# Attention in a four-stage transformer kernel: two heads side by side in TensorE's rows, with slopes and maxima as small products of their own

## The chip, the cores and the metric

The kernel is one program on one core of a Trainium2 chip. The metric is the device time of one execution in microseconds (us). The kernel before takes 2921.82 us, the median of three runs (2916.65 to 2928.54).

## The reference, cut to what matters

The input is 8 sequences of 512 tokens, 256 wide. Four layers follow each other, each after a layer norm and each added to its input: attention "a" (16 heads of 16, causal, with a slope per head), a mixture of experts, attention "b" (16 heads, low-rank keys and values, scores multiplied by a decay), and the same mixture of experts again. The change concerns the two attentions alone:

```
# a
scores = einsum('bhid,bhjd->bhij', q, k) / 4 - |j - i| * slope[h]
scores = where(j <= i, scores, -inf);  out = softmax(scores) @ v @ o_w
# b
k_rec, v_rec = (latent_kv @ W_up_k), (latent_kv @ W_up_v)
scores = einsum('bhqd,bhkd->bhqk', qh, k_rec) / 16 * exp(-0.01 * |t - t'|)
out = softmax(scores) @ v_rec @ W_o
```

## The kernel before

The program runs five phases one after the other: attention a, the first mixture of experts, attention b, the second, and a last sum. `attention` (from L92) is written once, and `decayed` selects b. What follows holds for both.

A batch (one sequence) is a round, and a round has four groups of four heads. For a group, queries and keys lie in stacks: `qst` and `kst` (L213, L214), tiles with the contraction in the rows, four heads and 512 positions in the columns. Each number is split in a high and a low part, so that 16 dimensions take 64 rows: 32 rows for the first pair of parts and 32 for the second. In b there are two forms of the query stack (`qst0` for keys before the query, `qst1` for keys after it), each with a factor of the decay in it. Below the 64 rows stand the small terms (`ROWS`, L123): in a the slopes (rows 64 and 65) and the maxima (rows 96 and 97), with rows of ones opposite; in b the decay and the maxima (rows 96 to 103). The rest of rows 64 to 95 is zero.

Three kinds of product use the stacks:

- The first pass (`pass1`, L537) makes the scores of one head and 128 queries, 128 rows by up to 512 columns, in one of three PSUM banks (a ring); VectorE takes the row maximum from there (`maximum`, L849) and frees the bank. In a the block of queries `qb` needs 128, 256, 384 or 512 columns, in b always 512. `pass1` runs two groups ahead. Maxima are transposed (`transpose_max`), split by ScalarE and VectorE, sent through DRAM and written as rows of the query stack (`load_max`).
- The second pass (`scores`, L554) makes transposed scores of a block of 128 keys, for a pair of heads at a time, in one of two double banks, with slopes or decay and minus the maximum in the same product (98 rows in a, 104 in b), and adds a mask by one bf16 product per head (L567). ScalarE takes the exponential (L745). Its widths are 512, 384, 256 and 128 columns in equal shares.
- `weigh` (L570) multiplies by the values, four heads in four strips of 32 columns of the array (a stationary of 128 rows by 32 columns each), over the same widths.

A step is one key block (and form): `scores` for two pairs of heads, four tiles (a) or two (b) of `pass1`, at some steps a stage of the next or the last batch (projections, transposes, layer norm), then `weigh` of the step before. A group of a has 4 steps and one of b 8, so a has 128 steps in all and b 256. The order is fixed by the loops of `round_` (L660), the same on every engine; semaphores hold the engines together. Before the first round, two groups (32 tiles) go through `pass1` by themselves.

The SyncE queue issues, in order: the stores of the split halves (`store_halves`), the loads of a group's stacks (`load_stack`, L388: 4 DMAs in a and 6 in b, of 32 rows by four heads by 512 each), and the way of the maxima. At the start ScalarE fills the lower rows of the query stacks with zeros (L701) and VectorE those of the key stacks (L909).

Of the kernel before, what the change touches and what calls it, by code (L numbers as in the profile page):

```python
# [19 lines left out]
F32 = mybir.dt.float32  # L20
# [8 lines left out]
P = 128  # L29
# [62 lines left out]
def attention(nc, sem, decayed, x_res, ident, identb, maskb, w_dram, tab, qk_dram, m_dram,  # L92
# [30 lines left out]
    ROWS = 104 if decayed else 98  # L123
# [4 lines left out]
    NMI = forms  # L128
# [72 lines left out]
    with ExitStack() as ctx:  # L201
# [20 lines left out]
        zero = sb("zero", [P, 1])  # L222
# [33 lines left out]
        fill_set = s("fill_set")  # L256
        q_filled = s("q_filled")
        k_filled = s("k_filled")
# [69 lines left out]
        TABS = 16 * G * (1 if decayed else 3)  # L328
# [4 lines left out]
        def _(sp):  # L333
# [21 lines left out]
            for g in range(G):  # L355
                if decayed:
                    sp.dma_start(kst[g][96:ROWS, :, :].bitcast(F32),
                                 tab["krow"].unsqueeze(1).broadcast_to([ROWS - 96, HG, L])).then_inc(tabs, 16)
                else:
                    if g == 0:  # L360

                        sp.wait_ge(q_filled, G)
                        sp.wait_ge(k_filled, 1)
                        sp.wait_ge(rows_out, 16 * len(tab["scratch"]))
                    sp.dma_start(kst[g][64:66, :, :].bitcast(F32),
                                 tab["alibi"][:, HG * g:HG * g + HG, :]).then_inc(tabs, 16)

                    for stack, row in ((qst[0][g], 64), (kst[g], 96)):
                        sp.dma_start(stack[row:row + 2, :, :].bitcast(F32),
                                     tab["ones"].unsqueeze(1).broadcast_to([2, HG, L])).then_inc(tabs, 16)  # L370
# [13 lines left out]
            def load_stack(n, r):  # L384

                g, n_ = r % G, n + r // G
                if g == 0:
                    for i in range(NHL):  # L388
                        wait_alone(sp, hl_out[i], 16 * stored(i, n_ + 1, 0))
                heads = slice(HG * g, HG * g + HG)  # L390
                wait_alone(sp, pv_done, ND * (G * n + r - G + 1))
                for d in range(2):
                    for f in range(forms):
                        sp.dma_start(qst[f][g][32 * d:32 * d + 32, :, :].bitcast(F32),
                                     qk_rows(f, n_)[heads, 0:2].rearrange("h r d t -> (r d) h t")
                                     ).then_inc(st_ready[g], 16)
                    sp.dma_start(kst[g][32 * d:32 * d + 32, :, :].bitcast(F32),
                                 qk_rows(forms, n_)[heads, d:d + 2].rearrange("h r d t -> (r d) h t")
                                 ).then_inc(st_ready[g], 16)

            def load_max(n, r):
# [97 lines left out]
        def _(pe):  # L499
# [36 lines left out]

            def pass1(ring, n, r, i):  # L537

                g, h, qb = r % G, i // TB, i % TB
                if i == 0:  # L540
                    pe.wait_ge(st_ready[g], 32 * (forms + 1) * (n + r // G + 1))
# [11 lines left out]
            def scores(n, g, d):  # L553
# [97 lines left out]
            pe.wait_ge(q_filled, G * forms)  # L651
            pe.wait_ge(k_filled, 1)
            pe.wait_ge(tabs, TABS)
            for i in range(HG * TB):
                pass1(ring_start, -1, 4, i)
            transpose_max(ring_start, -1, 4)
            for i in range(HG * TB):
                pass1(ring_start, -1, 5, i)

            def round_(n, kind):  # L660
                ring, (first, last, _) = rings[kind], kind
                for g in range(G):
                    for d in range(ND):
# [5 lines left out]
                        for r, i in tiles(g, d, last):  # L669
# [25 lines left out]
        def _(act):  # L695
            nc.scalar.nop().then_inc(p_ready, 2)
            act.wait_ge(fill_set, 1)
# [96 lines left out]
        def _(dve):  # L794
# [54 lines left out]
            def maximum(ring, n, r, i):  # L849

                wait_alone(dve, p1_mm, HG * TB * (G * n + r) + i + 1)
                h, qb = i // TB, i % TB
# [54 lines left out]
            nc.vector.memset(zero[:], 0.0).then_inc(fill_set, 1)  # L907
            for g in range(G):
                ms = nc.vector.memset(kst[g][64:96, :, :].bitcast(F32), 0.0)  # L909
            ms.then_inc(k_filled, 1)  # L910
# [888 lines left out]
```

## Time and profile before

| | us |
|---|---|
| median of 3 runs | 2921.82 |
| the profiled execution | 2922.86 |
| its span in the trace | 2921.2 |
| PE busy (share of the span) | 2345.9 (80%) |
| DVE busy | 1623.7 (56%) |
| ACT busy | 1201.5 (41%) |
| POOL busy | 920.1 (31%) |

PE is TensorE's matmuls and PEld its loads of the stationary operand. A matmul's row gives the start of the first of a group, how long the group lasted from that start to the last end, the line, the two operands with rows*columns of the stationary tile, and the shape of the moving one. Since matmuls are pipelined, the end of one lies behind the start of the next, and what one costs is read from start to start. The profiled execution is 1.0 us above the median, and its span is 1.7 us shorter than its time. Attention a runs from the start to about 590 us and attention b from about 1290 to 2190 us.

### The profile page before, as it was taken

The numbers are of one execution on the slowest core, as the hardware profiler recorded it, in microseconds if no ns is written. First come the engines' busy times: TensorE is split into PE (matmuls) and PEld (weight loads), VectorE is DVE, ScalarE is ACT, GpSimd is POOL, SyncE is SP. The second block draws the span as 40 slices with busy tenths as digits, with TensorE's granted clock in tenths as the row PEclk, the third lists the DMA queues.
The fourth block names the chain that finished last, engine by engine and source line by source line (L and its number), as shares of the span: only waits on it lengthen the run. The fifth ranks groups of instructions, "written<-read, shape, count | busy, mean of one in ns | idle before, by whom it ended". The sixth has DMA issues, their size and how long they took to land. (4 is left out here: it accounts for less than half of the span.)

```text
span 2921.2 us, 55293 instructions
## 1 busy us (share of the span) xinstructions
PE 2345.9 (80%) x15044; PEld 1621.6 (56%) x15045; DVE 1623.7 (56%) x5716; ACT 1201.5 (41%) x2439; POOL 920.1 (31%) x980
## 2 busy tenths in 40 slices
PE   5899999966664999954899999999986653999970
PEld 2455555534443999942455544555544332999970
DVE  4666666644552666653566656556625542666647
ACT  2333333420002666650455545545640000666650
POOL 0000000007774666630101011100005775566650
PEclk7999999986776999975899999999996766999995
DMA  6344343354335666657656656564407335666659
GB/s 186 82 98 103 96 99 99 93 159 173 126 137 193 192 190 188 186 161 168 140 128 131 135 129 134 120 144 108 93 20 259 126 124 187 189 189 188 189 171 370
DMA packets 266451, 438.33 MB, mean 150 GB/s; under 512 B 33880, under 2 KB 168936, under 8 KB 266296
## 3 DMA queue, kind: packets, MB, share of 16 engines
q1 hardware_dynamic: 199968, 288.73, 36.8%
q0 software_dynamic: 62112, 143.71, 16.4%
q10 hardware_dynamic: 4224, 4.19, 0.4%
q8 instruction: 60, 0.98, 0.2%
q14 instruction: 87, 0.71, 0.1%
HBM read 246.45 MB, written 190.14 MB: 149 GB/s over the span
## 5 line engine op out<-in xcount | busy, mean ns | idle before, releaser
L1489 POOL DMA_INDIRECT ys<-ey,eplace x448 | 432.7, 966 | 312.6 <-issue 191.8
L1520 PEld LDWEIGHTS ebg<-exT,ewup 128*128 128x128 f32 x3584 | 471.3, 192 | 32.3 <-DVE ewup L1591 7.5
L745 ACT ACTIVATE pt_b<-s_b,sfac_b 128x512 f32<-128x512 f32 (+3 forms) x512 | 379.5, 791 | 266.5 <-PE s_b L567 265.2
L1520 PE MATMUL ebg<-exT,ewup 128*128 128x128 f32 x3584 | 476.4, 276 | 3.8 <-DVE ehT L1598 3.4
L857 DVE CUSTOM_DVE_ANT_0 r_b<-r_b,dwin_b 128x512 f32<-128x512 f32 x512 | 343.9, 716 | 243.1 <-PE r_b L544 227.0
L1105 POOL DMA_INDIRECT xs<-rxn,idx x384 | 372.1, 969 | 170.2 <-issue 113.4
L1591 DVE COPY ewup<-w_exp 128x512 f32 x448 | 191.8, 429 | 333.4 <-PE ebg L1520 225.8
L857 DVE CUSTOM_DVE_ANT_0 r_a<-r_a,cwin_a 128x128 f32<-128x128 f32 (+3 forms) x512 | 238.4, 518 | 153.2 <-PE r_a L544 130.3
L564 PE MATMUL s_b<-qst_b,kst_b 104*128 104x128 f32 (+3 forms) x1024 | 280.6, 368 | 9.4 <-DMA qst_b<-m 5.2
L1528 PE MATMUL eby<-w_exp,ehT 128*128 x896 | 267.5, 381 | 0.8 <-ACT ey L1565 0.8
L745 ACT ACTIVATE pt_a<-s_a 128x1024 f32<-128x1024 f32 (+3 forms) x256 | 169.6, 702 | 235.3 <-PE s_a L567 235.2
L1565 ACT ACTIVATE ey<-eby,ext 128x256 f32<-128x256 f32 x448 | 212.4, 474 | 77.6 <-PE eby L1528 74.7
L564 PEld LDWEIGHTS s_b<-qst_b,kst_b 104*128 104x128 f32 x1024 | 157.0, 193 | 154.0 <-issue 87.5
L1511 PE MATMUL ebx<-ident,ext 128*128 128x128 f32 x896 | 172.5, 275 | 85.4 <-DMA ext<-xs 85.4
L544 PE MATMUL r_b<-kst_b,qst_b 96*128 96x512 f32 x512 | 197.1, 466 | 28.8 <-DMA kst_b<-qk 26.2
L1556 ACT COPY exT<-ebx 128x256 f32<-128x256 f32 x448 | 167.0, 373 | 85.9 <-PE ebx L1511 85.5
L583 PE MATMUL o_b<-pt_b,v_b 128*32 128x512 f32 (+3 forms) x2048 | 198.5, 460 | 1.7 <-ACT pt_b L745 1.2
L544 PE MATMUL r_a<-kst_a,qst_a 96*128 96x128 f32 (+3 forms) x512 | 156.8, 391 | 49.1 <-DVE mcol_a L857 32.1
L1560 ACT ACTIVATE eth<-ebg 128x128 f32<-128x128 f32 x448 | 124.4, 278 | 149.8 <-PE ebg L1520 148.8
L1511 PEld LDWEIGHTS ebx<-ident,ext 128*128 128x128 f32 x896 | 113.8, 143 | 86.4 <-DMA ext<-xs 86.4
L1152 PE MATMUL rx<-ident,rxn 128*128 128x128 f32 x128 | 31.4, 427 | 160.8 <-DVE rxn L1240 160.8
L461 POOL COPY v_b<-v_all_b 128x256 f32<-128x256 f32 x32 | 17.0, 569 | 434.1 <-PE o_b L583 434.1
(211 smaller groups left out, 3462.8 us busy)
## 6 DMA issues: line engine op xcount, KB each, us to landing
ext<-xs SPq DMA_DIRECT2D x448, 160.0 KB
qst_b<-qk SPq DMA_DIRECT2D x128, 256.0 KB, 6.6
part<-ys SPq DMA_DIRECT2D x8, 3072.0 KB
x_res<-ys POOLq DMA_DIRECT2D x42, 512.0 KB, 6.8
qst_a<-qk SPq DMA_DIRECT2D x64, 256.0 KB, 4.7
kst_a<-qk SPq DMA_DIRECT2D x64, 256.0 KB, 5.2
w_exp<-in_gu SPq DMA_DIRECT2D x4, 4096.0 KB
qk<-hi_b SPq DMA_DIRECT2D x64, 256.0 KB
```

Source lines behind the costliest of these rows:

```text
L544: nc.tensor.matmul(bank[:, 0:cols], qst[0][g][0:96, h, qb * P:(qb + 1) * P], kst[g][0:96, h, 0:cols], start=True, stop=True).then_inc(p1_m ...
L564: nc.tensor.matmul(sbank[pair][:, hh, q0:q1], kst[g][:, h, kb * P:(kb + 1) * P], qst[f][g][:, h, q0:q1], start=True, stop=False)
L583: mm = nc.tensor.matmul(obank[32 * h:32 * h + 32, q0:q1], v[:, kb, at:at + 32], pt[d % 2][h // 2][:, h % 2, q0:q1], start=d == 0, stop=d = ...
L745: nc.scalar.activation(pt[d % 2][pair][:, :, q0:q1], sbank[pair][:, :, q0:q1], ACT.Exp, scale=sfac[:, f, kb:kb + 1] if decayed else 1.0).t ...
L857: nc.vector.tensor_tensor_reduce(out=bank[:, 0:cols], in0=bank[:, 0:cols], in1=other, scale=1.0, scalar=LOW, op0=ALU.mult if decayed else ...
L1105: nc.gpsimd.indirect_dma_start(xs_dram, bass.IndirectOffsetOnAxis(ap=idx[p][:, i, k:k + 1], axis=0), xn[p][:, i, :], None).then_inc(sent[p ...
L1489: nc.gpsimd.indirect_dma_start(ys_dram, bass.IndirectOffsetOnAxis(ap=at, axis=0), y[q % NB][:], None).then_inc(y_out[q % NB], 16)
L1511: mm = nc.tensor.transpose(bx[q % 2][:, c, :], xt[q % NX][:, c * P:(c + 1) * P], ident[:])
L1520: mm = nc.tensor.matmul(bg[q % 2][:, half, :], wup[q % 2][:, (2 * c + half) * FI:(2 * c + half + 1) * FI], xT[q % 2][:, c, :], start=c == ...
L1528: nc.tensor.matmul(by[q % 2][:, :], hT[q % NH][:], w_exp[:, bass.ds(w + DC * 2 * FI, D)], start=True, stop=True).then_inc(y_mm, 1)
L1565: nc.scalar.activation(y[q % NB][:], by[q % 2][:], ACT.Copy, scale=xt[q % NX][:, bass.ds(column, 1)]).then_inc(y_ready, 1)
L1591: nc.vector.tensor_copy(wup[q % 2][:], w_exp[:, bass.ds(w, DC * 2 * FI)]).then_inc(wup_ready, 1)
```

## The change

The stacks become 128 rows by two pairs of heads by 512: the even head of a pair has rows 0 to 63, the odd one rows 64 to 127, and nothing but the 64 rows of parts is in them. The small terms move to stacks of their own: `qrow` (per group) and `krow`, 18 rows in a (two rows of slopes for each of 8 heads and two of maxima; `own` holds ones in the rows of the head's own slopes and zeros elsewhere) and 4 rows in b, at rows 0 and 64. Each product of before becomes a full product of 64 rows and a small one of 16 (slopes in a's first pass), 18 or 4 rows (slopes or decay, and maxima, in the second pass) that add up in the same bank; in b's first pass only the full product is left. The tiles of `pass1` come in pairs, the same block of queries for the two heads of a pair, and both banks are taken before the first product.

```diff
-        qst = [[sb(f"qst{f}_{g}", [ROWS, HG, L], F32R) for g in range(G)] for f in range(forms)]
-        kst = [sb(f"kst{g}", [ROWS, HG, L], F32R) for g in range(G)]
+        qst = [[sb(f"qst{f}_{g}", [P, 2, L], F32R) for g in range(G)] for f in range(forms)]
+        kst = [sb(f"kst{g}", [P, 2, L], F32R) for g in range(G)]
+        qrow = [sb(f"qrow{g}", [P, 2, L], F32R) for g in range(G)]
+        krow = [sb(f"krow{f}", [P, L], F32R) for f in range(forms)]
...
-                for d in range(2):
-                    for f in range(forms):
-                        sp.dma_start(qst[f][g][32 * d:32 * d + 32, :, :].bitcast(F32),
-                                     qk_rows(f, n_)[heads, 0:2].rearrange("h r d t -> (r d) h t")
+                for par in range(2):
+                    heads = slice(HG * g + par, HG * g + HG, 2)
+                    for d in range(2):
+                        at = 64 * par + 32 * d
+                        for f in range(forms):
+                            sp.dma_start(qst[f][g][at:at + 32, :, :].bitcast(F32),
+                                         qk_rows(f, n_)[heads, 0:2].rearrange("h r d t -> (r d) h t")
...
-                for f in range(forms):
-                    row = 96 + 4 * f
-                    sp.dma_start(qst[f][g][row:row + 2 * forms, :, :].bitcast(F32),
-                                 m_rows.rearrange("(h q) r t -> r h q t", q=TB)).then_inc(m_in, 16)
+                for par in range(2):
+                    row = 64 * par + NB - 2 * forms
+                    sp.dma_start(qrow[g][row:row + 2 * forms, :, :].bitcast(F32),
+                                 m_rows.rearrange("(p c) r t -> p r c t", p=2)[par]).then_inc(m_in, 16)
...
-                bank = ring.take(pe, ("p1", r, i), (p1_max, HG * TB * (G * n + r) + i + 1))
+                banks = [ring.take(pe, ("p1", r, i + par), (p1_max, HG * TB * (G * n + r) + i + par + 1))
+                         for par in range(2)]
                 cols = L if decayed else (qb + 1) * P
-                nc.tensor.matmul(bank[:, 0:cols], qst[0][g][0:96, h, qb * P:(qb + 1) * P],
-                                 kst[g][0:96, h, 0:cols], start=True, stop=True).then_inc(p1_mm, 1)
...
+                def product(par, **order):
+                    return nc.tensor.matmul(banks[par][:, 0:cols], qst[0][g][halves(par), h, at],
+                                            kst[g][halves(par), h, 0:cols], **order)
+
+                def slopes(par, **order):
+                    rows = slice(64 * par, 64 * par + H)
+                    return nc.tensor.matmul(banks[par][:, 0:cols], qrow[g][rows, h, at], krow[0][rows, 0:cols], **order)
+
+                if decayed:
+                    for par in range(2):
+                        product(par, start=True, stop=True).then_inc(p1_mm, 1)
+                else:
+                    slopes(0, start=True, stop=False)
+                    product(1, start=True, stop=False)
+                    product(0, start=False, stop=True).then_inc(p1_mm, 1)
+                    slopes(1, start=False, stop=True).then_inc(p1_mm, 1)
...
-                    for hh in range(2):
-                        h = 2 * pair + hh
-                        nc.tensor.matmul(sbank[pair][:, hh, q0:q1], kst[g][:, h, kb * P:(kb + 1) * P],
-                                         qst[f][g][:, h, q0:q1], start=True, stop=False)
...
+                    offsets(0, start=True)
+                    product(1, start=True)
+                    product(0, start=False)
+                    offsets(1, start=False)
...
-            for g in range(G):
-                for f in range(forms):
-                    nc.scalar.copy(qst[f][g][64:ROWS, :, :].rearrange("p h t -> p (h t)"),
-                                   zero[64:ROWS, :].broadcast_to([ROWS - 64, HG * L])).then_inc(q_filled, 1)
...
-            for g in range(G):
-                ms = nc.vector.memset(kst[g][64:96, :, :].bitcast(F32), 0.0)
```

Of the parts not shown, `offsets` is `slopes` for the second pass (`krow[f]` stationary, `NB` rows: 18 in a, 4 in b), the tables are loaded in other pieces (10 DMAs instead of 12 in a, 4 as before in b; the copy of the ones to DRAM, 4 KB, becomes one of `own`, 262 KB), and `maximum` writes its column at the even heads first.

The first place is one step of attention b on TensorE (s_b are the scores' banks, r_b the ring of the first pass, o_b the output of `weigh`); before:

```order
L564 MATMUL s_b<-qst_0_b,kst_b 128x256 x2
L567 MATMUL s_b<-maskb,identb 128x128 x2
L564 MATMUL s_b<-qst_0_b,kst_b 128x256 x2
L567 MATMUL s_b<-maskb,identb 128x128 x2
L544 MATMUL r_b<-kst_b,qst_2_b 128x512 x2
L583 MATMUL o_b<-pt_b,v_b 32x256 x4
```

The same step on TensorE now:

```order
L585 MATMUL s_b<-qrow_b,krow_b 128x256
L580 MATMUL s_b<-qst_0_b,kst_b 128x256 x2
L585 MATMUL s_b<-qrow_b,krow_b 128x256
L593 MATMUL s_b<-maskb,identb 128x128 x2
L585 MATMUL s_b<-qrow_b,krow_b 128x256
L580 MATMUL s_b<-qst_0_b,kst_b 128x256 x2
L585 MATMUL s_b<-qrow_b,krow_b 128x256
L593 MATMUL s_b<-maskb,identb 128x128 x2
L548 MATMUL r_b<-kst_b,qst_2_b 128x512 x2
L609 MATMUL o_b<-pt_b,v_b 32x256 x4
```

A pair of heads has four products of 4, 64, 64 and 4 rows where it had two of 104, ahead of the same two masks; the first pass still has two, of 64 rows, one in each half of the array.

The second place is the first pass in attention a on TensorE, four tiles in one step behind the masks; before:

```order
L567 MATMUL s_a<-maskb,identb 128x128 x2
L544 MATMUL r_a<-kst_a,qst_2_a 128x128
L544 MATMUL r_a<-kst_a,qst_2_a 128x256
L544 MATMUL r_a<-kst_a,qst_2_a 128x384
L544 MATMUL r_a<-kst_a,qst_2_a 128x512
L583 MATMUL o_a<-pt_a,v_a 32x256 x4
```

The same place in the same step now:

```order
L593 MATMUL s_a<-maskb,identb 128x128 x2
L553 MATMUL r_a<-krow_a,qrow_a 128x384
L548 MATMUL r_a<-kst_a,qst_2_a 128x384 x2
L553 MATMUL r_a<-krow_a,qrow_a 128x384
L553 MATMUL r_a<-krow_a,qrow_a 128x512
L548 MATMUL r_a<-kst_a,qst_2_a 128x512 x2
L553 MATMUL r_a<-krow_a,qrow_a 128x512
L609 MATMUL o_a<-pt_a,v_a 32x256 x4
```

The four blocks of one head became two blocks of two heads, so that every second step has the widths 128 and 256 and the others 384 and 512, and each pair of tiles has four products where it had two.

## Rows read from the trace of the kernel before

**Rows 1.** TensorE's line of the page's busy times: us, share, instructions.

```profile
PE 2345.9 (80%) x15044; PEld 1621.6 (56%) x15045; DVE 1623.7 (56%) x5716; ACT 1201.5 (41%) x2439; POOL 920.1 (31%) x980
```

**Rows 2.** Stretches: length; PE, PEld, DVE, ACT, POOL busy; granted clock; DMA share; GB/s.

```profile
100.00:580.00 480.00, 448.45 (x2775) 255.96 (x2771) 298.30 (x1127) 188.19 (x307) 17.30 (x34) 0.96 0.40 98
1400.00:2100.00 700.00, 669.35 (x4581) 363.37 (x4581) 427.07 (x1196) 377.98 (x550) 61.40 (x68) 0.97 0.60 128
...
600.00:700.00 100.00, 61.29 (x303) 40.63 (x303) 42.70 (x190) 14.94 (x27) 37.43 (x39) 0.74 0.61 204
```

**Rows 3.** Timeline of PE, one step of b of width 384: start, us, engine, line.

```profile
1708.28 0.62 PE L564 MATMUL s_b<-qst_b,kst_b 104*128 104x384 f32 x2
1708.74 0.29 PE L567 MATMUL s_b<-maskb,identb 128*128 128x128 bf16 x2
1708.84 0.59 PE L564 MATMUL s_b<-qst_b,kst_b 104*128 104x384 f32 x2
...
1709.36 0.71 PE L544 MATMUL r_b<-kst_b,qst_b 96*128 96x512 f32 x2
1710.00 0.64 PE L583 MATMUL o_b<-pt_b,v_b 128*32 128x256 f32 x8
```

**Rows 4.** Timeline of PE, narrow windows: 512 columns followed by the same or another tile shape.

```profile
1711.62 0.39 PE L544 MATMUL r_b<-kst_b,qst_b 96*128 96x512 f32 x1
1711.84 0.59 PE L523 MATMUL r_b<-xT_b,wq_b 128*128 128x512 f32 x1
...
1709.68 0.40 PE L544 MATMUL r_b<-kst_b,qst_b 96*128 96x512 f32 x1
...
1712.70 1.02 PE L523 MATMUL r_b<-xT_b,wq_b 128*128 128x512 f32 x2
...
1713.13 0.59 PE L523 MATMUL r_b<-xT_b,wq_b 128*128 128x512 f32 x1
1713.65 0.51 PE L583 MATMUL o_b<-pt_b,v_b 128*32 128x384 f32 x1
```

**Rows 5.** Timeline of PEld: loads of the stationary operand.

```profile
1709.34 0.30 PEld L544 LDWEIGHTS r_b<-kst_b,qst_b 96*128 96x128 f32 x2
...
1711.62 0.42 PEld L523 LDWEIGHTS r_b<-xT_b,wq_b 128*128 128x128 f32 x2
```

**Rows 6.** Timeline of PE, width 128 in b.

```profile
1710.57 0.44 PE L564 MATMUL s_b<-qst_b,kst_b 104*128 104x128 f32 x2
1710.95 0.42 PE L564 MATMUL s_b<-qst_b,kst_b 104*128 104x128 f32 x2
```

**Rows 7.** Timeline of PE, width 512 in a and the first pass behind it.

```profile
306.18 0.73 PE L564 MATMUL s_a<-qst_a,kst_a 98*128 98x512 f32 x2
...
306.85 0.71 PE L564 MATMUL s_a<-qst_a,kst_a 98*128 98x512 f32 x2
...
307.50 0.65 PE L544 MATMUL r_a<-kst_a,qst_a 96*128 96x128 f32 x3
308.37 0.50 PE L544 MATMUL r_a<-kst_a,qst_a 96*128 96x512 f32 x1 [0.22 <-DVE mcol_a L857]
308.76 0.28 PE L550 MATMUL r_a<-ident,mcol_a 128*16 128x128 f32 x1
```

**Rows 8.** Timeline of DVE, two of the maxima of that step.

```profile
307.95 0.30 DVE L857 CUSTOM_DVE_ANT_0 r_a<-r_a,cwin_a 128x128 f32<-128x128 f32 x1 [1.26 <-PE r_a L544]
...
308.57 0.60 DVE L857 CUSTOM_DVE_ANT_0 r_a<-r_a,cwin_a 128x384 f32<-128x384 f32 x1
```

**Rows 9.** Timelines before the first rounds: fills and the work behind them, stack loads, first pass.

```profile
1283.89 10.87 ACT L701 CAST qst_b<-zero_b 40x2048 fp32r<-40x2048 f32 x6
1306.27 0.59 ACT L707 COPY xT_b<-r_b 128x512 f32<-128x512 f32 x1 [11.51 <-PE r_b L507]
...
50.89 1.09 PE L544 MATMUL r_a<-kst_a,qst_a 96*128 96x128 f32 x3 [16.35 <-DMA kst_a<-qk]
50.99 0.43 SPq L397 DMA_DIRECT2D kst_a<-qk  x1
```

More of the change, by code:

```diff
@@ L122, in attention @@
     UNITS = 2 * TB * forms
-    ROWS = 104 if decayed else 98
+    NB = 4 if decayed else 18
     NP1 = H * TB
@@ L127, in attention @@
     ND = len(duos)
-    NMI = forms
+    NMI = 2
     m_rows = m_dram[:, 0:2 * forms, :]
@@ L327, in attention @@
         LOADED = 16 * (4 + len(tables))
-        TABS = 16 * G * (1 if decayed else 3)
+        TABS = 16 * 2 * (forms if decayed else 1 + G)
         block = ctx.enter_context(nc.Block())
@@ L353, in _ @@
                     sp.dma_start(wup[:, i, :], begin[name]).then_inc(w_in, 16)
-            for g in range(G):
+            if not decayed:
+                sp.wait_ge(rows_out, 16 * len(tab["scratch"]))
+            for par in range(2):
                 if decayed:
-                    sp.dma_start(kst[g][96:ROWS, :, :].bitcast(F32),
-                                 tab["krow"].unsqueeze(1).broadcast_to([ROWS - 96, HG, L])).then_inc(tabs, 16)
-                else:
[L360 to L370, printed above, removed]
+                    for f in range(forms):
+                        sp.dma_start(krow[f][64 * par:64 * par + NB, :].bitcast(F32),
+                                     tab["krow"][f]).then_inc(tabs, 16)
+                else:
+                    sp.dma_start(krow[0][64 * par:64 * par + NB, :].bitcast(F32), tab["alibi"][par]).then_inc(tabs, 16)
+                    for g in range(G):
+                        sp.dma_start(qrow[g][64 * par:64 * par + H, :, :].bitcast(F32),
+                                     tab["own"][:, 2 * g:2 * g + 2, :]).then_inc(tabs, 16)
             def qk_rows(f, n):
@@ L561, in scores, with product, offsets @@
                     pe.wait_ge(p_ready, NP2 * n + UNITS * g + 2 * d + pair + 1)
-                    for hh in range(2):
-                        h = 2 * pair + hh
-                        nc.tensor.matmul(sbank[pair][:, hh, q0:q1], kst[g][:, h, kb * P:(kb + 1) * P],
-                                         qst[f][g][:, h, q0:q1], start=True, stop=False)
+                    def product(par, **order):
+                        nc.tensor.matmul(sbank[pair][:, par, q0:q1], kst[g][halves(par), pair, kb * P:(kb + 1) * P],
+                                         qst[f][g][halves(par), pair, q0:q1], stop=False, **order)
+                    def offsets(par, **order):
+                        rows = slice(64 * par, 64 * par + NB)
+                        nc.tensor.matmul(sbank[pair][:, par, q0:q1], krow[f][rows, kb * P:(kb + 1) * P],
+                                         qrow[g][rows, pair, q0:q1], stop=False, **order)
+                    offsets(0, start=True)
+                    product(1, start=True)
+                    product(0, start=False)
+                    offsets(1, start=False)
                     for hh in range(2):
@@ L668, in round_ @@
                             pe.wait_ge(on_ready, G * n - 1) if not first else pe.wait_ge(ml_ready, 1)
-                        for r, i in tiles(g, d, last):
+                        for r, i in tiles(g, d, last)[::2]:
                             pass1(ring, n, r, i)
@@ L1698, in hybrid_kernel @@
         kv_dram = [dram(f"kv{i}", [D, D]) for i in range(2)]
-        scratch = {n: dram(n, ins[n].shape) for n in ("krow", "alibi", "ones")}
+        scratch = {n: dram(n, ins[n].shape) for n in ("krow", "alibi", "own")}
         xs_dram = dram("xs", [XROWS, XW])
@@ L1743, in constants @@
     slope = (2.0 ** (-8.0 / H)) ** (np.arange(H) + 1)
-    t = {"ident": np.eye(P), "alibi": np.stack(split12(slope[:, None] * (j[None, :] - mid)))}
-    t["krow"], t["ones"] = np.zeros((8, L)), np.ones((2, L))
+    t = {"ident": np.eye(P), "alibi": np.ones((2, H + 2, L)), "own": np.zeros((H, H // 2, L))}
+    for h, parts in enumerate(zip(*split12(slope[:, None] * (j[None, :] - mid)))):
+        t["alibi"][h % 2, h // 2 * 2:h // 2 * 2 + 2] = parts
+        t["own"][h // 2 * 2:h // 2 * 2 + 2, h // 2] = 1.0
+    t["krow"] = np.zeros((2, 4, L))
     for f, sign in ((0, -1.0), (1, 1.0)):
         high, low = split12(np.exp(sign * LDECAY * (j - mid)))
-        t["krow"][4 * f:4 * f + 4] = [high, low, low, high]
+        t["krow"][f] = [high, low, low, high]
     t["cwin"] = np.zeros((P, L))
```

32 lines of the change are left out of this document (13 added, 19 removed).

## The prediction

> **What bounds the kernel now.** I read the busy times first: TensorE is the busiest engine with 80% of the span, the others have 56% or less [rows 1]. Since that is a mean over five phases, the stretches come next. In the rounds of attention a PE is busy 448.45 of 480 us, in those of b 669.35 of 700, at a granted clock of 0.96 and 0.97, while DVE has 62 and 61% and ACT 39 and 54% [rows 2]. So in both attentions TensorE's own sequence sets the time, and what a step of it gets longer, the kernel gets longer. The third view is the timeline of PE, read from start to start, for the price of each piece of a step.
>
> Four prices are needed. (1) Streaming: the second product of `pass1`, 512 columns, is followed after 0.22 us by a projection of the same tile shape [rows 4], which is 0.43 ns per column, 0.137 us for the mean width of 320. (2) Loading a stationary of 128 columns: two loads last 0.42 us together where their matmuls space them by 0.22, so one lasts about 0.20, and 0.30 where nothing does, so one begins 0.10 to 0.11 behind the other, and I take 0.11 [rows 4, 5]. Behind a product of the same shape the load is hidden: L523's begin at 1711.62, together with the matmul ahead of them [rows 4, 5]; the first of a run is not, since the two 512-column products start 0.32 apart, 0.11 + 0.21 [rows 3, 4]. (3) Changing the tile shape: from 128 by 128 to `weigh`'s 128 by 32, the next start comes 0.32 instead of 0.22 us after a 512-column product, and 0.52 instead of 0.43 after a two-pass one [rows 4]. A change costs 0.09 to 0.10, I take 0.095, and the load behind it is not begun early. (4) A pair of heads in `scores`, masks included: 0.67 and 0.65 us at 512 columns [rows 7], 0.56 and 0.52 at 384 [rows 3], 0.38 at 128 [rows 6]; with 0.43 interpolated for 256 the mean is 0.50, of which the two masks are 0.10 (1708.74 to 1708.84) [rows 3].
>
> **What the change does to a step.** The question that decides is whether TensorE changes its tile shape when only the number of rows changes (4, 16 or 18, then 64, then 128). Every change in the trace of before also alters the columns, so it shows no such case. The bounds: nothing, if the halves of the rows are simply independent, or the full 0.095 and an exposed load of 0.11, as for columns. I take the second: it is the only price of a change of shape in the rows, and it was the same behind two different kinds of product [rows 4]. The Trainium skill ("TensorEngine Tiling (Array Packing)", Tiling Modes, Key Properties) goes the same way further than these rows: it counts the 32-row and the 64-row tiles as modes of their own and says that a change of mode, not of tile, drains the engine. By that rule the sum is the one below; no run here shows it for rows.
>
> *Second pass.* A pair was two products of one shape; it is now small, full, full, small, then the masks. The two full ones, adjacent and in different halves, I let run side by side, as `weigh`'s four column strips do (eight records in 0.64 us [rows 3]). That leaves three serial pieces of streaming and three shapes (small, full, mask). The first pair of a step follows `weigh`, whose change of shape is paid already: 0.11 + 0.137, twice (0.095 + 0.11 + 0.137), 0.095 to the masks, 0.10 for them: 1.13 us. The second pair follows masks: 0.095 more, 1.22. Against 0.50 each that is 0.63 + 0.72 = 1.35 us a step, and 128 + 256 = 384 steps give **+517 us**. If rows changed shape for nothing, it would be 0.11 + 2 x 0.137 + 0.10 = 0.48 a pair, no change.
>
> *First pass in b.* Two products of 512 took 0.64 us up to `weigh` [rows 3]. Now 0.095 into the shape, 0.11, one stream of 0.22 for both, 0.01, and 0.095 out of it as before: 0.53. That is 0.11 less, and 256 steps give **-28 us**; without the change of shape on the way in and out of rows, -0.205 and -52.
>
> *First pass in a.* Four tiles took 307.50 to 308.76, 1.26 us [rows 7]. The fourth had to wait for VectorE to free the first's bank, 0.70 us after the first's stream had ended (307.67, to 308.37); for a tile of 384 columns the maximum takes 0.60 instead of 0.30 [rows 8], so 1.00. Now each second pair of tiles takes both its banks at once and waits for the first tile of the pair ahead. Even steps (128, 256): the full products of the first pair end at 0.095 + 0.165 + 0.26 = 0.52, the bank is free at 1.22, and three pieces of 0.22, 0.315 and 0.315 end at 2.07. Odd steps (384, 512): 0.74, free at 1.74, end at 2.92. The mean of 2.50 is 1.24 above 1.26, and 128 steps give **+158 us**. VectorE's own work is the same, in another order of heads.
>
> *The rest.* Where a stage or the transpose of the maxima follows `pass1` there is one more change of shape: 11 of a round's steps, 16 rounds, 0.095 each: **+17**. Loads of stacks: 8 DMAs for 4 in a and 12 for 6 in b, of half the size, the same bytes. In the rounds they are two groups ahead and hidden; before them PE waits 16.35 us for the first stack while SyncE issues at some 0.43 to 0.48 a DMA [rows 9], so 4 + 6 more issues: **+5**. The maxima's second DMA in a stands behind the same wait and is issued within that price. The fills that go (10.87 us of ACT in b) end 11.51 us before ACT gets its next work [rows 9], so they give nothing; the larger copy of `own` at the start lies under the loads of weights. The 32 tiles of `pass1` ahead of the rounds are held by VectorE in either kernel.
>
> Sum: 517 - 28 + 158 + 17 + 5 = +669. PE is idle 31.6 us in 480 and 30.7 in 700 [rows 2], some 70 over both attentions, partly for others who now have more time; half of it goes, -35. So +634 on the profiled execution's 2922.9 (span 2921.2 and 1.7 around it; the median of the runs is 1 us lower, which I neglect): **3555 us**.
>
> **The rivals.**
> *Rows are free, the halves run side by side.* Then the second pass stays (-12), b's first pass gives -52, a's first pass still waits for its two banks (even 1.25, odd 1.99, mean 1.62: +46), and +5: **2910 us**. If that wait is covered by PE's idle time, it is 2864. For it speaks that `weigh`'s strips do run together [rows 3]; against it, that these strips share one shape. The Trainium skill ("TensorE: Matmul & The Clock Gate", Part 3: Packing small matmuls) has matmuls in different row groups starting some 4 ns apart. By that rule the time is this rival's if tiles of 32 and of 64 rows count as one mode; no row of before bears it out.
> *Only 128 rows against less is a change of shape, small and full products mix freely.* A pair takes 0.58 behind `weigh` and 0.67 behind masks (+0.25 a step, +97), a's first pass 1.72 on the mean (+58), b's -28, stages +17, issues +5, idle time -10: +139, **3060 us**. It is slower, at a fifth of my size. It too needs one property that no row shows, that two shapes are under way at once.
> *The clock falls as well.* With more waiting between streams the granted clock may fall: where PE was busy 61% it was 0.74 on the mean, between its levels of 1.2 and 2.4 GHz [rows 2]. Streams are about half of the new rounds' 1950 us or so; at 0.87, halfway down, they cost some 100 us more, at 0.74 some 300. That is the upper end of the forecast's own range. Against it: there the idle time came in long waits, here it would be in pieces of 0.1 us.
>
> **How the numbers follow.** The forecast has 0.58, with its own range of 3390 (a change of rows at half the price of one of columns) to 3720 (the clock at about 0.87). The mixing of small and full has 0.17, the free halves 0.22 (0.13 of it with the wait covered, faster; 0.06 the same; 0.03 slower), and 0.03 is for anything else, slower. The time is that of the likeliest, 3555. The range leaves out the upper tenth of the forecast and the lower half of the free halves: 2900 to 3720. About 0.5% (15 us) is what a measurement can tell from no change here; faster by more has 0.13, within it 0.07, slower 0.80.
>
> **What would show it.** In a step of b after the change: the first small product and the full one behind it start 0.34 us apart at 320 columns (a few ns if the halves are free, 0.14 less if only the drain is missing); the two full ones start within 0.02 us; the mask comes about 0.095 after the last small stream. The two products of b's first pass start within 0.02 us, and `weigh` 0.42 after them. In a the third tile of a step waits for DVE. PE's share in the rounds stays over 90% by its records. The forecast is wrong if a full product starts while the small one in the other half is still streaming.

## The result, and the profile after

The change makes the kernel slower: 4458.66 us (median of 4 runs) against 2925.18 (4 runs), a ratio of 1.525 with an interval of 1.5187 to 1.5313. The direction was forecast, the size was not: 3555 us were predicted, and the range ended at 3720.

The page's busy times and granted clock of the changed kernel, which answer to [rows 1] (the second line is the clock in 40 slices, in tenths of full speed):

```profile
PE 3886.3 (87%) x17092; PEld 2220.3 (50%) x17093; DVE 1654.7 (37%) x5706; ACT 1221.1 (27%) x2427; POOL 919.4 (21%) x980
...
PEclk6556565565556779995656565665656556769996
```

PE has 14% more instructions and is busy 66% longer. The clock row says why the two don't go together: 5 and 6 stand wherever attention runs (a in the first 30% of the span, b from 45 to 83%), 6 to 9 in the mixtures of experts. The same stretches as in [rows 2], after (length; PE, PEld, DVE, ACT, POOL busy; granted clock; DMA share; GB/s):

```profile
100.00:900.00 800.00, 779.09 (x2635) 376.54 (x2635) 242.55 (x816) 143.94 (x224) 13.06 (x25) 0.59 0.16 43
2200.00:3400.00 1200.00, 1187.49 (x4717) 534.68 (x4717) 375.31 (x1044) 349.26 (x473) 57.19 (x62) 0.61 0.30 66
```

PE is busy 97 and 99% of the rounds, more than before, at 0.59 and 0.61 of full speed instead of 0.96 and 0.97. From the first to the last matmul of each phase, a takes 1326 instead of 606 us and b 1686 instead of 877 (before, a's last matmul starts at 620 us, later than the 590 that stand above): together +1529, which is all of the span's +1526.

The clock is not low everywhere, so the new sequence can be read at either level. First where it is full: PE's timeline in b (start, us, engine, line), a first pass and `weigh`, then the pairs of width 384 that answer to [rows 3]:

```profile
2364.51 0.50 PE L548 MATMUL r_b<-kst_b,qst_b 64*128 64x512 f32 x2
2364.95 1.06 PE L609 MATMUL o_b<-pt_b,v_b 128*32 128x512 f32 x8
2365.94 0.44 PE L585 MATMUL s_b<-qrow_b,krow_b 4*128 4x384 f32 x1
2366.31 0.44 PE L580 MATMUL s_b<-qst_b,kst_b 64*128 64x384 f32 x2
2366.68 0.44 PE L585 MATMUL s_b<-qrow_b,krow_b 4*128 4x384 f32 x1
2367.06 0.28 PE L593 MATMUL s_b<-maskb,identb 128*128 128x128 bf16 x2
2367.27 0.44 PE L585 MATMUL s_b<-qrow_b,krow_b 4*128 4x384 f32 x1
```

The three pieces start 0.37 us apart, and 0.095 + 0.11 + 0.165 = 0.37 was predicted for this width. The two full products are one row with x2: their starts lie 3 ns apart. The mask comes 0.38 after the last small start, where the prediction's terms give 0.26 (0.165 and a change of 0.095), and the next pair 0.21 later, where they give 0.305. The two errors cancel: the pair takes 1.33 (1.31 by the prediction's terms). The first pass takes 0.44 up to `weigh` (0.42). The same in the middle of b's rounds, where the clock is at the lower level, 1.2 GHz:

```profile
2506.26 1.94 PE L609 MATMUL o_b<-pt_b,v_b 128*32 128x512 f32 x8
2508.12 0.47 PE L585 MATMUL s_b<-qrow_b,krow_b 4*128 4x128 f32 x1
...
2511.18 0.79 PE L548 MATMUL r_b<-kst_b,qst_b 64*128 64x512 f32 x2
2511.90 1.93 PE L609 MATMUL o_b<-pt_b,v_b 128*32 128x512 f32 x8
2513.77 0.68 PE L585 MATMUL s_b<-qrow_b,krow_b 4*128 4x384 f32 x1
2514.38 0.69 PE L580 MATMUL s_b<-qst_b,kst_b 64*128 64x384 f32 x2
2515.00 0.68 PE L585 MATMUL s_b<-qrow_b,krow_b 4*128 4x384 f32 x1
2515.61 0.39 PE L593 MATMUL s_b<-maskb,identb 128*128 128x128 bf16 x2
2515.93 0.68 PE L585 MATMUL s_b<-qrow_b,krow_b 4*128 4x384 f32 x1
```

A piece is 0.61 now and the pair 2.16. The streaming grows by 0.155, to 0.32 (512 columns take 0.427 at this level in the test stream below), and the exposed load and the change of shape by 0.085. Work that the change did not touch pays too: `weigh` at 512 columns takes 1.86 instead of 0.99. Last a first pass in a, tiles of 128 and 256 columns, which answers to [rows 7]:

```profile
272.69 0.32 PE L553 MATMUL r_a<-krow_a,qrow_a 16*128 16x128 f32 x1
272.94 0.33 PE L548 MATMUL r_a<-kst_a,qst_a 64*128 64x128 f32 x2
273.20 0.32 PE L553 MATMUL r_a<-krow_a,qrow_a 16*128 16x128 f32 x1
273.83 0.38 PE L553 MATMUL r_a<-krow_a,qrow_a 16*128 16x256 f32 x1 [0.31 <-DVE mcol_a L875]
274.14 0.55 PE L548 MATMUL r_a<-kst_a,qst_a 64*128 64x256 f32 x2
274.62 0.58 PE L553 MATMUL r_a<-krow_a,qrow_a 16*128 16x256 f32 x1
275.12 1.22 PE L519 MATMUL r_a<-xT_a,wk_a 128*128 128x512 f32 x1
```

The wait for VectorE is there, before the second pair of tiles. In the midst of that pair the clock falls: of three equal pieces the first takes 0.31, the others 0.48 and 0.50. With 0.31 for these too, the step's 2.43 would be 2.07, which is what the prediction has for it. The two even steps at full clock from start to end take 2.08 and 2.14, the eight odd ones 2.91 to 3.00 (2.92 predicted). In the shortest of each two errors cancel here too: the second pair starts 0.08 to 0.10 earlier than predicted, and its first piece is 0.09 longer.

So at full clock the sums for a pair and for the shortest steps hold to about 0.02 us, though not every term in them; what is left is the clock. Two theories offer themselves. **Stops**: the drained array between pieces is what lowers it, as the prediction's clock rival had it, only more strongly. **Rows**: it is the small products, which hold the array for a whole stream with 4, 16 or 18 of 128 rows at work.

### The profile page after: what moved, and what is told of

The parts are those of the page before. It is cut to its first block and busy times, and to the rows that moved or that the text cites. A ratio compares the mean times of both kernels' runs of the same rounds, so it can differ in the third digit from the quotient of the medians.

```text
span 4447.3 us, 60275 instructions
## 1 busy us (share of the span) xinstructions
PE 3886.3 (87%) x17092; PEld 2220.3 (50%) x17093; DVE 1654.7 (37%) x5706; ACT 1221.1 (27%) x2427; POOL 919.4 (21%) x980
## 5 line engine op out<-in xcount | busy, mean ns | idle before, releaser
L763 ACT ACTIVATE pt_b<-s_b,sfac_b 128x512 f32<-128x512 f32 (+3 forms) x512 | 406.6, 794 | 988.5 <-PE s_b L593 987.9
L585 PE MATMUL s_b<-qrow_b,krow_b 4*128 4x128 f32 (+3 forms) x1024 | 580.1, 567 | 3.7 <-issue 3.7
L875 DVE CUSTOM_DVE_ANT_0 r_a<-r_a,cwin_a 128x128 f32<-128x128 f32 (+3 forms) x512 | 253.5, 501 | 739.6 <-PE r_a L548 737.2
L585 PEld LDWEIGHTS s_b<-qrow_b,krow_b 4*128 4x128 f32 x1024 | 259.7, 254 | 393.8 <-issue 312.3
L553 PE MATMUL r_a<-krow_a,qrow_a 16*128 16x128 f32 (+3 forms) x512 | 298.2, 582 | 55.3 <-DVE mcol_a L875 37.4
L585 PE MATMUL s_a<-qrow_a,krow_a 18*128 18x256 f32 (+3 forms) x512 | 295.9, 578 | 0.0
L580 PE MATMUL s_b<-qst_b,kst_b 64*128 64x128 f32 (+3 forms) x1024 | 292.0, 568 | 0.0
L609 PE MATMUL o_b<-pt_b,v_b 128*32 128x512 f32 (+3 forms) x2048 | 289.8, 653 | 0.6 <-ACT pt_b L763 0.6
L585 PEld LDWEIGHTS s_a<-qrow_a,krow_a 18*128 18x128 f32 x512 | 130.8, 255 | 197.0 <-issue 182.1
L553 PEld LDWEIGHTS r_a<-krow_a,qrow_a 16*128 16x128 f32 x512 | 133.2, 260 | 176.8 <-issue 109.6
```

The lines of the kernel that those rows point to most:

```text
L553: return nc.tensor.matmul(banks[par][:, 0:cols], qrow[g][rows, h, at], krow[0][rows, 0:cols], **order)
L580: nc.tensor.matmul(sbank[pair][:, par, q0:q1], kst[g][halves(par), pair, kb * P:(kb + 1) * P], qst[f][g][halves(par), pair, q0:q1], stop=F ...
L585: nc.tensor.matmul(sbank[pair][:, par, q0:q1], krow[f][rows, kb * P:(kb + 1) * P], qrow[g][rows, pair, q0:q1], stop=False, **order)
L609: mm = nc.tensor.matmul(obank[32 * h:32 * h + 32, q0:q1], v[:, kb, at:at + 32], pt[d % 2][h // 2][:, h % 2, q0:q1], start=d == 0, stop=d = ...
L763: nc.scalar.activation(pt[d % 2][pair][:, :, q0:q1], sbank[pair][:, :, q0:q1], ACT.Exp, scale=sfac[:, f, kb:kb + 1] if decayed else 1.0).t ...
L875: nc.vector.tensor_tensor_reduce(out=bank[:, 0:cols], in0=bank[:, 0:cols], in1=other, scale=1.0, scalar=LOW, op0=ALU.mult if decayed else ...
```

## The experiments

Runs without an interval are single runs. The kernel before ran beside each of them on the same chip (2915 to 2921 us). The first kernel with small products of 128 rows and the three of the last part ran on another chip than the rest.

### Streams by themselves, and the order of the pieces

The first kernel puts test streams of 512-column products ahead of a's first round, with stretches of 128-row products between them; their results are overwritten, the rest is the changed kernel.

```diff
+                for i in range(100):
+                    nc.tensor.matmul(out(2 * i), q[0:64, i % 2, at], k[0:64, i % 2, :], start=True, stop=True)
+                dense()
...
+                for i in range(100):
+                    nc.tensor.matmul(out(2 * i), sq[0:H, i % 2, at], sk[0:H, :], start=True, stop=True)
```

> The changed kernel with seven test streams on TensorE put ahead of the first round of attention a (their results are overwritten): 100 products of 64 rows in one half, 160 of 64 rows alternating between the halves, 100 of 16 rows, 40 times small-full-full-small, 40 times small-small-full-full, 40 times a 128x128 product and one of 128x32, each 512 columns (the last 128) and with 60 dense 128-row products ahead of it. Theory 'stops' (the granted clock falls because changes of tile shape leave the array empty): the first three streams stay at 2.4 GHz, 0.22 us a product in one half, 0.11 a product with two halves; the last three fall to 1.2 GHz, with about 0.43 us a piece before the fall and 0.72 behind it. Rival 'rows' (the clock falls because few rows are active): the streams of 64 rows in one half and of 16 rows fall to 1.2 GHz (0.43 us a product) although they never stop, and the stream of 128x128 and 128x32 stays at 2.4 GHz.

Its six stretches in order: 64 rows in one half, 64 rows alternating halves, 16 rows alone, the change's order, small-small-full-full, and a tile of 128 columns alternating with one of 32:

```profile
98.10:120.90 22.80, 22.80 (x101) 18.32 (x100) 0.00 (x0) 0.00 (x0) 0.00 (x0) 1.00 0.00 1
134.80:153.10 18.30, 18.30 (x161) 14.91 (x160) 0.00 (x0) 0.00 (x0) 0.00 (x0) 1.00 0.00 1
167.10:206.00 38.90, 38.90 (x101) 29.48 (x100) 0.00 (x0) 0.00 (x0) 0.00 (x0) 0.56 0.00 0
221.30:276.60 55.30, 55.30 (x161) 22.01 (x160) 0.00 (x0) 0.00 (x0) 0.00 (x0) 0.54 0.00 0
292.40:346.50 54.10, 54.10 (x161) 21.66 (x160) 0.00 (x0) 0.00 (x0) 0.00 (x0) 0.55 0.00 1
361.50:391.70 30.20, 30.20 (x121) 12.77 (x119) 0.00 (x0) 0.00 (x0) 0.00 (x0) 1.00 0.00 1
```

The third line decides. One hundred 16-row products follow each other without a change of shape and without an idle moment, and the clock is 0.56; they start 0.23 us apart at first and 0.427 later. The last line changes shape at every piece and keeps 1.00. So stops are not needed for a low clock, and these stops are not enough for one. One forecast of the rows theory failed: 64 rows in one half keep the clock as well. (64 rows in alternating halves take 0.114 us a product, twice the rate of one half.)

A second kernel only reorders the pieces, small, small, full, full:

```diff
-                    offsets(0, start=True)
-                    product(1, start=True)
-                    product(0, start=False)
-                    offsets(1, start=False)
+                    for par in range(2):
+                        offsets(par, start=True)
+                    for par in range(2):
+                        product(par, start=False)
```

> The changed kernel with the four products of a pair in the order small, small, full, full in both passes (one change of shape fewer, and the small ones side by side too). By the change-of-shape account a pair loses one of its three serial pieces (0.342 us at full clock, about 0.56 at half). Theory 'stops': the clock comes up only a little, since three changes of shape a pair remain; the clock stays near 0.6 to 0.7 and the time falls by 768 and 256 pieces, some 450 to 600 us, to about 3900 us. Rival 'rows': the number of active rows is hardly another one, the clock stays at 0.6, and the time is 3880. If the order itself did not matter (small ones not side by side), 4450.

3677.37 us. That is 781 less, more than the serial piece that it saves, and some 200 below what either theory gave:

```profile
100.00:700.00 600.00, 545.26 (x2406) 261.50 (x2406) 206.00 (x740) 131.11 (x204) 11.25 (x22) 0.63 0.20 55
2000.00:3000.00 1000.00, 956.40 (x5729) 445.68 (x5727) 448.13 (x1314) 413.46 (x567) 79.95 (x88) 0.83 0.42 99
```

b's clock rises to 0.83. The likely reason, not tested by itself, is that the two small products now run together and so fill less of the time. In the test stream this order had 0.55; there nothing but these pieces ran, while in b `weigh` and the projections lie between them.

### More rows for the same small products

Zeros added up to 64 rows leave the result as it is and give the small products the shape of the full ones (a needs a second tile, `kslope`, for its first pass):

```diff
                     def offsets(par, **order):
-                        rows = slice(64 * par, 64 * par + NB)
+                        rows = halves(par)
```

> The changed kernel with its small stacks filled up with zeros to 64 rows, so that small and full products have one tile shape and only masks, stages and the value product change it. Change-of-shape account: a pair costs 0.58 to 0.67 us at full clock, 3060 us in all. Theory 'stops': two of four changes a pair are gone and the streams run in pairs, the clock rises to 0.8 or more, 3050 to 3400 us. Rival 'rows': all products are of 64 rows with two halves at work, half of them zeros; if zero rows count as idle the clock stays at 0.6 and the time is 3700 or more.

3127.03 us. The stretches of its rounds, and one pair:

```profile
100.00:580.00 480.00, 407.76 (x3017) 215.49 (x3017) 253.72 (x921) 160.13 (x255) 14.26 (x28) 0.98 0.30 83
1500.00:2200.00 700.00, 652.09 (x4816) 313.77 (x4816) 397.76 (x1116) 341.56 (x484) 63.84 (x68) 0.94 0.55 119
```

```profile
1801.09 0.49 PE L589 MATMUL s_b<-qrow_b,krow_b 64*128 64x512 f32 x1
1801.10 0.72 PE L584 MATMUL s_b<-qst_b,kst_b 64*128 64x512 f32 x2
1801.44 0.39 PE L589 MATMUL s_b<-qrow_b,krow_b 64*128 64x512 f32 x1
1801.76 0.28 PE L597 MATMUL s_b<-maskb,identb 128*128 128x128 bf16 x2
1801.98 0.50 PE L552 MATMUL r_b<-kst_b,qst_b 64*128 64x512 f32 x2
```

Small and full start together now, and the clock is 0.98 and 0.94. If rows are what counts, rows of zeros count too; the stops theory had the clock rise here as well. The prediction's second rival, at 3060, described this kernel: only 128 against less still changes shape. A further kernel also writes the masks as products of 64 rows, so that nothing in a pair changes shape:

```diff
-                    for hh in range(2):
-                        mm = nc.tensor.matmul(sbank[pair][:, hh, kb * P:(kb + 1) * P], identb[:],
-                                              maskb[:, f, :], start=False, stop=True)
+                    for c in range(2):
+                        for par in range(2):
+                            mm = nc.tensor.matmul(sbank[pair][:, par, kb * P:(kb + 1) * P], identb[halves(par), c, :],
+                                                  maskb[halves(par), 2 * c + f, :], start=False, stop=c == 1)
```

> As the one with small stacks of 64 rows, and the masks too are products of 64 rows in the half of their head (two a head), so that a step changes its shape only around the value product and the stages, as often as the kernel before. Theory 'stops': the clock is back at 0.95 and the time within 2860 to 2960 us, near the kernel before. Rival 'rows': the clock stays at 0.6 to 0.7 and the time is 3500 or more.

2983.11 us, above the 2860 to 2960 that were expected: b takes 864 us, 12 less than before, a 681, 75 more. What a waits for in 480 us of its rounds (in all, times, longest), the longest entry:

```profile
PE r_a L559 <- DVE mcol_a L882: 74.5, 99, 1.6
```

This is the wait of the prediction's first-pass term, alone now: the tiles of `pass1` in pairs find their two banks taken. The padded kernels change two things at once, rows and changes of shape. The next one keeps part of the changes.

### Many rows, with part of the stops kept

The small products get 128 rows, zeros again, and keep a shape other than that of the full ones. So the three serial pieces stay, with two changes of shape in a pair instead of four:

```diff
-                        rows = slice(64 * par, 64 * par + NB)
-                        nc.tensor.matmul(sbank[pair][:, par, q0:q1], krow[f][rows, kb * P:(kb + 1) * P],
-                                         qrow[g][rows, pair, q0:q1], stop=False, **order)
+                        nc.tensor.matmul(sbank[pair][:, par, q0:q1], krow[f][par][:, kb * P:(kb + 1) * P],
+                                         qrow[g][:, pair, q0:q1], stop=False, **order)
```

> The changed kernel with each small product taken over all 128 rows (its fixed operand is zero but for the head's own small rows), so that small products share the shape of the masks and the full ones of 64 rows do not: the three serial pieces of a pair stay (small, two full side by side, small), two of the four changes of shape go. At full clock a pair costs 0.93 us, a's first pass 1.1 us a step more than before, and the kernel some 3350 us. Theory 'rows' (the granted clock fell because most of the stream time had 4 to 18 rows active): the clock in the rounds is 0.9 or more and the time 3300 to 3500 us. Rival 'stops' (it fell because of serial pieces with an empty array between them): the pieces and most of the gaps are still there, the clock stays at 0.6 to 0.75, the time is 3900 us or more.

3589.96 us, between the ranges of the two theories. Its rounds:

```profile
100.00:700.00 600.00, 573.48 (x2515) 306.30 (x2513) 219.33 (x766) 137.24 (x214) 11.65 (x23) 0.76 0.20 55
1900.00:2600.00 700.00, 681.23 (x4205) 351.68 (x4201) 331.73 (x934) 307.22 (x420) 53.42 (x57) 0.97 0.46 101
```

In b the clock is back with two of the four changes of shape still there; here zeros count as rows, since changes of shape at every piece kept 1.00 in the test stream. In a it is only 0.76, which neither theory had. There the first pass has stops of its own, and waits for VectorE besides:

```profile
PE r_a L556 <- DVE mcol_a L877: 26.1, 76, 0.6
```

So two last kernels. One puts half of a step's first-pass tiles between the two pairs of `scores`, which gives VectorE time; the other is a second set of test streams.

```diff
-                        scores(n, g, d)
...
+                        scores(n, g, d, [0])
...
+                        for r, i in todo[:ahead]:
+                            pass1(ring, n, r, i)
+                        scores(n, g, d, [1])
+                        for r, i in todo[ahead:]:
                             pass1(ring, n, r, i)
```

> The variant with small products over 128 rows, with half of the first pass's tiles between the two pairs of the second pass. There attention a had a granted clock of 0.76 and waited 0.31 us for VectorE in each step, attention b 0.97. If those waits brought a's clock down, it is 0.9 or more without them and attention a takes some 800 instead of 1032 us. If a's clock is low for its number of serial pieces with gaps alone, it stays at 0.75 to 0.8 and a takes 950 to 1000 us.

```profile
100.00:700.00 600.00, 595.71 (x3406) 333.15 (x3407) 291.22 (x1048) 183.46 (x289) 15.67 (x30) 0.99 0.28 76
1600.00:2300.00 700.00, 680.27 (x4168) 348.41 (x4166) 332.41 (x923) 308.66 (x422) 54.57 (x57) 0.97 0.47 104
```

3357.76 us, a's clock 0.99, and a takes 801 instead of 1032 us. The wait before the first pass is gone from a's rounds. So among products of 64 and 128 rows the stops alone do not lower the clock, nor do the waits alone (74.5 us of them left a at 0.98 with the 64-row masks). Stops and waits together did, as far as two single runs on different chips, which also differ in the order of the work, can show it.

> The changed kernel with five other test streams ahead of the first round of attention a, 512 columns each, 60 dense 128-row products ahead of each: (1) 40 times a 128-row product and two of 64 rows side by side; (2) 160 of 16 rows alternating between the halves; (3) 40 times 16 rows, then 128 rows; (4) 40 times 64 rows in one half, then 128 rows; (5) 40 times 16 rows, then two of 64 rows side by side. All but (2) change the tile shape at every piece, so their gaps are alike, some 0.42 us a piece at full clock. Theory 'rows': (1) and (4) keep 2.4 GHz, (2) and (5) lose it, (3) is in between and open. Rival 'stops, with rows deciding nothing but the case without stops': (1), (3), (4) and (5) behave alike, all keeping the clock or all losing it.

Its five streams (here too the test products' results are overwritten) in order: 128 rows then two of 64; 16 rows in alternating halves; 16 rows then 128; 64 rows in one half then 128; 16 rows then two of 64:

```profile
97.30:131.60 34.30, 34.30 (x121) 14.71 (x119) 0.00 (x0) 0.00 (x0) 0.00 (x0) 1.00 0.00 0
145.70:175.90 30.20, 30.20 (x161) 23.46 (x160) 0.00 (x0) 0.00 (x0) 0.00 (x0) 0.58 0.00 1
192.30:245.60 53.30, 53.30 (x81) 21.35 (x81) 0.00 (x0) 0.00 (x0) 0.00 (x0) 0.55 0.00 0
261.30:295.20 33.90, 33.90 (x81) 14.79 (x81) 0.00 (x0) 0.00 (x0) 0.00 (x0) 1.00 0.00 0
309.00:362.60 53.60, 53.60 (x121) 21.47 (x120) 0.00 (x0) 0.00 (x0) 0.00 (x0) 0.55 0.00 0
```

The third and the fourth line are the cleanest pair. Both have 80 products of 512 columns and a change of shape at each; with 64 rows the clock stays at 1.00 and a piece takes 0.42 us (33.9 over 80), with 16 rows it is 0.55 and 0.67. The changes of shape are the same, the rows are not: at equal stops the rows decide. Whether the stops add to it stays open. The third line has 72 rows on the mean of its products and loses the clock, while 64 rows without a stop keep it in the first set of streams. So either a small product counts whatever stands beside it, or the drained time between the pieces counts with it; no run separates these.

### What a better version would be

From the kernel before, the same interleaving by itself (`scores` and `pass1` as they were), on one chip with two mixtures: a as before with b of the 64-row masks, and that with both attentions interleaved.

> The kernel before with one change of order on TensorE: half of a step's first-pass tiles stand between the two pairs of heads of the second pass, the other half behind the second pair. If TensorE's wait for the maxima in attention a (0.22 us ahead of the fourth tile) is what a better order wins, a gets some 20 to 30 us shorter: 2890 to 2900 us. Rival: the wait moves to the masks' banks or the exponentials, and the time is 2921 within 0.3%.

2869.71 us (4 runs, ratio 0.981, interval 0.9781 to 0.984): 1.9% faster than the kernel before, and 20 us better than the expectation's range. In its profile a takes 32 us less than before (20 to 30 were expected), and b 14 less, which was not expected. Its wait for VectorE in 450 us of a's rounds, where before had 29.0 us and 105 times in 480:

```profile
PE r_a L544 <- DVE mcol_a L862: 8.5, 6, 1.4
```

> Attention a as in the kernel before, attention b as in the variant whose small products and masks have 64 rows too. If b's part of that variant carries over, attention b takes 864 instead of 876 us and the kernel 2905 to 2915 us, 0.3 to 0.5% faster than before. Rival: the 12 us were the spread of one execution, and the time is that of before within 0.3%.

2914.57 us (10 runs, ratio 0.998, interval 0.9967 to 0.9994): of the 64-row b's gain some 7 us are left, which fits the expectation and its rival alike.

> Attention a as before and attention b with all its products of 64 rows, both with the first pass's tiles between the two pairs of the second pass. If both gains hold and add, 2870 to 2895 us, 1 to 2% faster than before; if only one holds, 2890 to 2915; if neither, 2921.

2891.56 us (4 runs, ratio 0.9896, interval 0.9874 to 0.9917), slower than the plain interleaving: its b takes 882 us, that of the plain interleaving 863. In 650 us of its rounds PE waits for `pt` from ScalarE (10.9 us) and for stack loads (7.5), against 1.8 and 3.0 there. The largest entry is another, which the plain interleaving has not. Below it stands a queue that loads instructions (packets, MB, share of 16 engines), first of this kernel, then of the plain interleaving:

```profile
PE s_b L1471 <- issue: 19.1, 4, 5.2
...
q8 instruction: 104, 1.70, 0.3%
...
q8 instruction: 60, 0.98, 0.1%
```

These are stops of 3.7 to 5.2 us before the first pair of a round, for which the profile names no releaser, and together they are as long as the difference between the two b. The kernels with the 64-row b have them all (18.1 us in four stops with the 64-row masks, 18.6 with a as before). That these kernels wait for instructions there fits the queue's 1.70 against 0.98 MB, but no run shows it.

## Why the prediction was wrong

**What bounds the kernel** was right: PE's own sequence, busy 97 and 99% of the new rounds (over 90% was named as the sign).

**The change of shape in the rows** was the choice that decided, and it was right to the size: 0.37 us a piece at 384 columns, against 0.37 predicted and a few ns by the rivals. The Trainium skill's sentence that a change of mode drains the engine ("TensorEngine Tiling (Array Packing)", Tiling Modes, Key Properties) holds for rows alone, as the 4-row and 64-row starts, 0.37 us apart, show. Its other rule, products in different row groups starting some 4 ns apart ("TensorE: Matmul & The Clock Gate", Part 3: Packing small matmuls), holds for two 64-row halves (3 ns) and not for a 4-row product beside a 64-row one. So the *free halves* and the *free mixing* were both wrong for this kernel; the step that the second describes was there once zeros made the shapes equal (3127 against 3060).

**Second pass, +517**: right at full clock (1.33 against 1.31 a pair), in part by luck: the mask stands 0.12 later and the next pair 0.095 less far behind it than predicted, and the sign "about 0.095 after the last small stream" failed (0.21). **First pass in b, -28**: right in size at full clock (0.44 against 0.42). **First pass in a, +158**: the wait is where it was put, and the shortest steps at full clock, 2.08 and 2.91, are as predicted (2.07 and 2.92), again by two errors of some 0.09 that cancel. **Idle time, -35**: PE's idle share did fall, from 6.6 and 4.4% to 2.6 and 1.0%. The stages' +17 and the issues' +5 were not isolated. The final sum is 2 us off: 2922.9 + 634 is 3557, where 3555 stands.

**The step that failed** is *The clock falls as well*, which was taken only as the upper end of the forecast's own range, at 0.87. It was wrong in three ways.
- The cause. "With more waiting between streams" looked at idle time, and the argument against it was that pieces of 0.1 us are short. The runs show that short stops between products of 64 and 128 rows leave the clock alone (1.00 with 64 rows then 128 in the second set of streams, 0.97 in b with the 128-row small products), and that few rows at work lower it, with stops or without. In a that is not all: with small products of 128 rows it stayed at 0.76 until the waits for VectorE were gone. PE's busy share, beside which the prediction read the clock, says nothing of it: it rose.
- The level. 0.59 and 0.61, not 0.87 or 0.74. 210 of the 768 pairs have their first two starts at the full clock's distance, the other 558 do not.
- What it multiplies. The working let only the streams grow. The loads and the changes grew with them (0.37 to 0.61 a piece where streaming alone gives 0.525), and so did all the old work beside them.

In numbers: the span grew by 1526 us, 634 were predicted, and some 890 are the clock's, if the other terms are taken as confirmed. Summed over PE's rows in the two traces, from each start to the next, `scores` with its masks takes 972 us more (517 predicted), the first pass in a 262 (158), that in b 3 (-28), `weigh` 139 (nothing predicted) and everything else 153 (-13 with the idle time). On the median a pair costs 0.55, 0.69, 0.84 and 0.98 more at the low level for 128 to 512 columns; with the widths evenly mixed that is 0.77 x 558, about 430, nearly all of the excess in `scores`.

## What to carry to other kernels

A product with few rows took as long as one with many here (0.23 us for 16 and for 64 rows), and it also cost TensorE its clock, and so slowed all the work around it. If it can't go into the rows of a larger product, pad it with zeros to the shape of its neighbours, which brought the clock back and let the halves run together (4459 to 3127 us with hardly anything else changed). Before splitting a product, count the changes of shape that follow, some 0.2 us each at 2.4 GHz besides the streaming, and look at the rows that are at work, not only at the busy share. When an engine waits for the reader of its banks, moving other work in between was worth more here (1.9%) than any form of this change.

## What was not expected of the hardware

- 16-row products back to back, with no gap, bring the granted clock from 1.00 to 0.56 on the mean of 39 us; 64 rows in one half keep 1.00. Rows of zeros count: with them b's clock is 0.94 to 0.97 instead of 0.61.
- At 1.2 GHz a piece between two changes of shape takes 0.61 instead of 0.37 us at 384 columns: its fixed part (load and drain) grows from 0.205 to 0.29, besides the streaming.
- Two 64-row products in different halves take the time of one (0.114 us a product alternating, 0.228 in one half).
